# Attention block: the maxima over the scores run eleven tiles ahead instead of ten

### What is the reference?

```python
h = group_norm(x, norm_w, norm_b)                       # 32 groups
qkv = einsum('oc,bcl->bol', qkv_w, h.reshape(B, C, L)) + qkv_b
q, k, v = ...                                           # (B, 8, 1024, 64) each
attn = softmax(einsum('bnqd,bnkd->bnqk', q, k) * 64 ** -0.5, axis=-1)
h = einsum('bnqk,bnkd->bnqd', attn, v)
h = einsum('oc,bcl->bol', proj_w, h) + proj_b
return h.reshape(B, C, H, W) + x
```

### What was edited?

`MAXES_AHEAD` goes from 10 to 11. The max tile at each place of a period is now the one that stood at the next place; one more is made before the first step, one fewer in the last. `max_columns` follows: for the second half of the queries it stood behind the max tile of period 1, `m` = 1, and now stands behind that of `m` = 0, ahead of `inverses`; for the next step's first half it moves in the same way in period 3. The waits for the next step's keys and queries belong to the max tile (`step`), so they move too:

```diff
-    MAXES_AHEAD = 10
+    MAXES_AHEAD = 11
...
             def finish():
                 first = 2 * LT * (T - 1)
-                for e in range(6):
+                for e in range(5):
                     if e == 0:
                         pe.wait_ge(s_maxed, first + MAXES_AHEAD)
                         pe.wait_ge(s_sub, first + 2)
                     if e >= 3:
                         pe.wait_ge(s_maxed, first + MAXES_AHEAD + e - 2)
-                    max_tile(1, 1, 2 + e, tiles[e % 3])
+                    max_tile(1, 1, 3 + e, tiles[e % 3])
...
-                pe.wait_ge(s_maxed, first + 2 * LT - 2)
+                pe.wait_ge(s_maxed, first + 2 * LT - 1)
                 key_totals(LAST - 1, 0, tiles[0])
                 for b in range(LT):
                     for e in range(2):
                         if b == 0:
-                            pe.wait_ge(s_maxed, first + 2 * LT - 1 + e)
+                            pe.wait_ge(s_maxed, first + 2 * LT)
...
-                for e in range(6):
-                    reduce_max(first + MAXES_AHEAD + e, 1, 2 + e, tiles[e % 3])
+                for e in range(5):
+                    reduce_max(first + MAXES_AHEAD + e, 1, 3 + e, tiles[e % 3])
```

### What did one profiled run look like?

One profiled execution on the slowest core, in us unless ns is written; L12 is line 12 of the kernel. 1 busy time (PEld: TensorE's weight loads), 2 busy tenths in 40 slices (PEclk: granted clock), 3 DMA queues, 4 the chain that ended last, 5 costly groups with the idle time before them and its releaser, 6 DMA issues.

```text
span 3527.7 us, 60488 instructions
## 1 busy us (share of the span) xinstructions
PE 3417.7 (97%) x23864; PEld 1442.6 (41%) x23864; DVE 2773.9 (79%) x2807; ACT 1993.5 (57%) x2409; POOL 2709.4 (77%) x1388
## 2 busy tenths in 40 slices
PE   1899999999999999999999999999999999999999
PEld 1443444444444444444444444444444444444443
DVE  7688877777877877877877877877877777877776
ACT  1355655555555555655555555555555555555554
POOL 1278878878878878878878878878878878877775
PEclk9999999999999999999999999999999999999999
DMA  2011221222221221222221222222222221221212
GB/s 97 19 49 37 59 69 55 55 73 55 56 72 55 57 71 55 58 70 55 59 69 55 56 72 55 56 72 55 56 72 55 56 72 55 57 71 43 57 53 90
DMA packets 214715, 212.23 MB, mean 60 GB/s; under 512 B 122017, under 2 KB 122273, under 8 KB 214433
## 3 DMA queue, kind: packets, MB, share of 16 engines
q1 hardware_dynamic: 214432, 208.37, 21.2%
HBM read 173.15 MB, written 34.61 MB: 59 GB/s over the span
## 4 chain that ended last, share of the span: by engine, by line
PE 91%; DVE 3%; DMA 2%; SPq 1%; ACT 1%; issue 1%; POOL 0%; DVEq 0%; POOLq 0%
PE pv L555 26%; PE side L453 10%; PE side L455 9%; PE side L454 9%; PE tile L498 8%; PE tile L539 6%; PE tile L543 6%; PE tile L541 6%; PE side L465 3%; PE side L467 3%; PE side L466 3%; PE tile L564 2%; DMA z_cols<-z_rows 1%; DVE prob_all L1009 1%; SPq L349 1%
## 5 line engine op out<-in xcount | busy, mean ns | idle before, releaser
L1134 POOL TENSOR_TENSOR key_sums_all<-key_sums_all,prob_all 128x1024 f32<-128x1024 f32 x765 | 1808.2, 2364 | 418.6 <-ACT prob_all L758 364.4
L758 ACT ACTIVATE prob_all<-prob_all,exp_bias 128x1024 f32<-128x1024 f32 x1024 | 1173.2, 1146 | 1007.6 <-DVE prob_all L1009 991.5
L993 DVE TENSOR_REDUCE neg_max<-tile 128x2 f32<-128x1024 f32 x1024 | 1250.9, 1223 | 604.9 <-PE tile L498 604.3
L1009 DVE TENSOR_TENSOR prob_all<-tile,shift 128x1024 f32<-128x1024 f32 x1024 | 1218.8, 1211 | 30.2 <-DMA shift<-neg_rows 21.1
L555 PE MATMUL pv<-prob_all,v 128*64 128x512 f32 x4096 | 936.4, 599 | 0.3 <-ACT o_raw L784 0.3
L555 PEld LDWEIGHTS pv<-prob_all,v 128*64 128x64 f32 x4096 | 270.8, 136 | 540.0 <-issue 527.9
L1131 POOL TENSOR_TENSOR key_sums_all<-prob_all 128x1024 f32<-128x1024 f32 x128 | 302.6, 2364 | 160.6 <-ACT prob_all L758 160.6
L498 PE MATMUL tile<-k_hi,q_hi 64*128 64x512 f16 x2048 | 410.5, 398 | 15.5 <-DVE neg_max L993 13.1
L539 PE MATMUL tile<-q_hi,k_hi 64*128 64x512 f16 x2048 | 389.5, 377 | 8.3 <-DVE prob_all L1009 8.3
L453 PE MATMUL side<-h_hi,w_hi 128*128 128x512 f16 x1016 | 389.2, 383 | 1.4 <-DVE w_lo L942 1.4
L541 PE MATMUL tile<-q_lo,k_hi 64*128 64x512 f16 x2048 | 389.2, 376 | 0.0
(11 more groups left out here) (124 smaller groups left out, 3320.4 us busy)
## 6 DMA issues: line engine op xcount, KB each, us to landing
shift<-neg_rows SPq DMA_DIRECT2D x256, 256.0 KB, 4.1
denom<-inverse_sums SPq DMA_DIRECT2D x256, 128.0 KB, 3.0
x_res<-in_x SPq DMA_DIRECT2D x120, 256.0 KB, 4.9
out_y<-y_tile SPq DMA_DIRECT2D x120, 256.0 KB, 3.9
x_norm<-in_x SPq DMA_DIRECT2D x58, 512.0 KB, 3.8
z_cols<-z_rows SPq DMA_DIRECT2D x256, 2.0 KB, 2.1
prob_all<-in_L_conv_qkv_w SPq DMA_DIRECT2D x3, 1024.0 KB, 13.0
o_hi<-in_x SPq DMA_DIRECT2D x4, 512.0 KB, 5.9
```

The lines of the kernel that those rows point to most:

```text
L758: act.activation(prob[u % SLOTS], prob[u % SLOTS], ACT.Exp, bias=exp_bias[:, 0:1], scale=SCALE).then_inc(s_exp, 1)
L993: dve.tensor_reduce(neg_max[qh][:, :, j, kh], bank[:], AX_X, ALU.max, negate=True).then_inc(s_maxed, 1)
L1009: dve.tensor_tensor(prob[u % SLOTS], bank[:], shift[qh][:], ALU.add).then_inc(s_sub, 1)
L1134: pool.tensor_tensor(acc, acc, prob[u % SLOTS], ALU.add).then_inc(s_pool, 1)
```

### How long did it take before?

| | |
|---|---|
| Median of 3 runs | 3526.58 us |
| The profiled execution | 3529.52 us, of it 3527.7 us span |
| TensorE matmul, busy | 3417.7 us (97%) |
| VectorE, busy | 2773.9 us (79%) |
| GpSimd, busy | 2709.4 us (77%) |
| ScalarE, busy | 1993.5 us (57%) |
| Chain that ended last | PE 91%, DVE 3%, DMA 2% |
| Granted TensorE clock, mean | 0.996 of full speed |

### What did the forecast say?

The prediction took TensorE to bound the kernel, busy for 97% of the span. Its terms summed as 3526.6 - 8 + 19 = 3537 us, with a range of 3520 to 3556 us.

### Faster or slower?

New time over old: 1.0056, so slower.

The changed kernel took 3546.82 us (median of 6 runs, 3545.73 to 3548.1), beside 3526.83 us for the kernel before (3525.24 to 3528.85). The ratio is 1.0056, 95% interval 1.0043 to 1.0069: slower by about 20 us. The span of the profiled execution grew from 3527.7 us to 3545.2 us, by 17.5 us.

A forecast was written before the change was run, and what follows sets the result against it.

The forecast's parts named there:

- The loss: Third max tile of period 1 on TensorE: stalls for K1's evacuation, 0.3 us over 62 steps, 19 us.
- The gain: TensorE's waits for shifted tiles at the first score products, 8.3 us: earlier join of the maxima gains 8 us.
- The case for faster: K1 in time in most steps, all 21 us of shift waits TensorE's: about 3506 us; faster by over 0.2%: chance 0.18.

### Why was the prediction right or wrong?

The prediction was 3537 us, a gain of 8 us and a loss of 19 us on 3526.6 us; 3546.82 us was measured, inside the stated range. The direction and the place of the cost were right. The forecast rise was half of what came, mainly because the gain did not come.

**The main cause.** With eleven tiles of lead the third max tile of period 1 reads K1, the second half of the next step's keys, whose side product TensorE has made just before and ScalarE has yet to evacuate. The gap between the second and that third max tile grew from 0.972 to 1.242 us, 16.5 us over 61 steps, of a span that grew by 17.5 us. With ten tiles of lead and nothing changed but this one wait moved to K1, the kernel took 3542.29 us, beside 3525.03 us before; with eleven tiles and K1 evacuated ahead of the exponential it took 3529.56 us. So the wait makes the cost, and the order on ScalarE makes the wait long.

**The loss: right in kind and nearly in size.** The forecast was a stall of 0.2 to 0.6 us, 0.3 us on average, 19 us in all, with ScalarE late because its exponential waits for a shifted tile, and that for VectorE's reciprocal of the sums, and that for four small DMAs. The trace has 0.27 us on average in this gap and 1.4 us in all in the next, 17.9 us together. The average hides two kinds of step: in 37 of the 61 the gap is 0.94 us, 0.05 us over its floor of 0.89, and in the other 24 it is 1.71 us. That the size came out so near is partly luck: it was taken from the reciprocal's average wait, 0.62 us, and few steps are near it, as 38 of these waits are 0.27 to 0.36 us and 25 are above 0.5 us. The chain behind the stall was shown as well: with the reciprocal moved behind the first two shifted tiles the gap is 0.937 us in every step, within 0.002, and the kernel takes 3529.54 us.

**The gain: the step that failed.** The prediction booked 8 us, from TensorE's 8.3 us of waits for shifted tiles ahead of score products. VectorE's waits for the shift (the row of maxima that comes back by DMA) did go, from 21.1 to 2.4 us, as forecast. But TensorE's 8.3 us were not their echo: 6.2 us of them lie in the first 300 us and 0.7 us behind 3360 us, and after the change they are 8.6 us. At the place where the shift's waits could reach TensorE, in period 2, the gap between the second and third max tile shrank by 0.24 us over 61 steps. VectorE waited in slack there: even 40.2 us of such waits, with the reciprocal moved behind the shifted tiles, made this gap only 2.25 us longer than before the change. With 0.24 us in the place of 8, the sum would have been 3545 us.

**The case for faster.** The prediction's rival at 3506 us needed K1 in time in most steps and all 21 us of the shift's waits to be TensorE's. K1 was nearly in time in 37 of 61 steps, but the second condition was far off.

**What stays open.** The two kernels that take the stall away, one with K1 evacuated ahead of the exponential and one with the reciprocal later, are still 4.5 us above the kernel before by their runs (ratios 1.0013, from 1.0003 to 1.0022, and 1.0011, from 1.0002 to 1.0021), while over the 61 steps their traces are only 1.2 and 1.8 us longer. The trace of the kernel before is of an execution of 3529.52 us, longer than each of its 25 other executions (3528.85 us at most), and its second step starts at 183.2 us where the five other traces have 181.6 to 181.9. So what is set against this trace is short by some microseconds, the growth of the span too. A part of the 4.5 us is the wait for K1 at its best: the gap is never under 0.936 us, where it was 0.89 us before, and the gap behind it is 3.926 us with this wait, where it was 3.903 us. Over 61 steps that is about 4.3 us, an estimate from these four numbers. The late steps that each kernel has or lacks come on top, and no run closes that sum.

### What carries over to other kernels?

A deeper lead moves not only the work, but also the waits for its inputs. Before moving a consumer one place forward, look for the input that is made last, and for what stands ahead of its evacuation on that engine's list. A total of waits is booked as gain only where the bounding engine waits at the same place and in the same stretch: look at where in the run the wait lies, and at the gaps of the bounding engine there.

### What did the runs show of the hardware?

In period 1 of each step four small DMAs bring the sums to VectorE for its reciprocal. Their lateness was the source of the two kinds of step, those in which K1 was nearly in time and those in which it was late. In the changed kernel the time from the first issue to the reciprocal was about 3.93 us in the 37 steps of the first kind and 4.14 to 5.28 us in the 24 others. The late steps are mostly the same in both kernels: the 5th to the 11th, most from the 27th to the 40th, and the 58th to the 62nd.

In 15 steps of each kernel the four issues on SyncE took over 2.6 us together, where 2.44 is usual, mostly since one of them took 1.1 to 2.0 us in place of 0.6. In the 9 other late steps of the changed kernel the issues were as short as usual, but the last of the four DMAs landed 2.67 to 3.42 us after its issue, where 2.07 us is usual. Over the whole run long issues often lie 20 or 21 issues apart, or a multiple of it, so that they drift along a step's list and meet the small DMAs in some stretches only. What makes an issue long or a landing late was not tried.
